# A selective scan on 8 cores: new slot tables, a table for Y's products, U's halves joined, first dt rows ahead of the bulk

## The diff under test

The slot tables are written anew. U of both halves waits for the second addition, and its four products alternate between the halves. The products DT and the two exponentials go by tables of leads in half slots, whose values keep their places; Y's products go by such a table too, with places from half a slot ahead of the old one to two slots behind it. At the start SyncE loads U's rows of four steps, waits for the dt rows of the first half unit, then loads the rows of four more steps and the rest. `EVICTED` is empty, so `ER` isn't used.

```diff
-PE_LATE = {"xm0": 2, "xm1": 4, "z0": 7, "z1": 7, "dt0": 8, "dt1": 8, "bt": 9, "bc": 10, "xt": 12}
+PE_LATE = {"xm0": 0, "xm1": 2, "z0": 6, "z1": 7, "dt0": 8, "dt1": 8, "bt": 9, "bc": 9, "xt": 10}
...
-            "ln": 15, "mid_xb": 19, "hi_dt": 23, "mid_dt": 24}
+            "ln": 14, "mid_xb": 16, "hi_dt": 19, "mid_dt": 21}
...
-POOL_LATE = {"w": 16, "r1_xb0": 16, "r1_xb1": 19, "cl0": 19, "cl1": 20, "lo_xb0": 23, "lo_xb1": 24, "r1_dt": 24,
-             "lo_dt": 25}
+POOL_LATE = {"w": 13, "r1_xb0": 14, "r1_xb1": 17, "cl0": 17, "cl1": 19, "lo_xb0": 20, "lo_xb1": 20, "r1_dt": 21,
+             "lo_dt": 24}
...
+PE_DT0 = [6, 6, 6, ...]
+PE_DT1 = [4, 4, 4, ...]
+PE_Y = [-3, -2, -3, -3, -3, -1, -4, -2, -1, -3, -1, -1, -1, -1, -1, -1, -5, -3, -5, -3, -2, -5, -5, -4, -2, -3, -6,
+        -4, -5, -5, -3, -2]
+ACT_A0 = [5, 5, 5, ...]
+ACT_A1 = [3, 3, 3, ...]
+EVICTED = []
...
+def due(leads, now):
+    return [T for T in range(max(now // 2 - 4, 0), min(now // 2 + 9, SEQ)) if 2 * T - leads[T % TU] == now]
...
-            load_rows(0)(0, first=True, q1=FIRST_Q, loaded=first_rows)
-            load_rows(0)(0, first=True, q0=FIRST_Q)
+            load_rows(0)(0, first=True, q1=FIRST_Q, loaded=first_rows[0])
+            sp.wait_ge(decay_rows[0][0], 16 * NB * PARTS)
+            load_rows(0)(0, first=True, q0=FIRST_Q, q1=2 * FIRST_Q, loaded=first_rows[1])
+            load_rows(0)(0, first=True, q0=2 * FIRST_Q)
...
-                for e in range(HALVES):
-                    pe.wait_ge(h_done, HALVES * T + e + 1)
-                    for g in range(PH):
+                pe.wait_ge(h_done, HALVES * (T + 1))
+                for g in range(PH):
+                    for e in range(HALVES):
...
+            def scan_products(now):
+                for T in due(PE_Y, now):
+                    scan_y(*divmod(T, TU))
+                for T in due(PE_DT1, now):
+                    scan_dt(T, 1)
+                for T in due(PE_DT0, now):
+                    scan_dt(T, 0)
...
                     scan_u(m * TU + t + 1)
-                    if t:
-                        scan_y(m, t - 1)
-                    elif m:
-                        scan_y(m - 1, TU - 1)
-                    scan_dt(m * TU + t + AHEAD, 1)
-                    scan_dt(m * TU + t + AHEAD + 1, 0)
+                    scan_products(2 * (m * TU + t))
...
+                    scan_products(2 * (m * TU + t) + 1)
```

More of the change, by code:

```diff
@@ L46 @@
 A_RING, U_RING = 4, 2
-AHEAD = 2
+E_RING = 4
 LORA_ROWS = 4 * S
@@ L73 @@
 }
-PE_EARLY = {"embT": 23, "h0": 24, "xnT": 31}
-PE_LATE = {"xm0": 2, "xm1": 4, "z0": 7, "z1": 7, "dt0": 8, "dt1": 8, "bt": 9, "bc": 10, "xt": 12}
[L83 to L87, removed]
@@ L88 @@
-ACT_LATE = {"xnT": 1, "xm": 7, "cv0": 7, "silu": 8, "dtx": 9, "na": 10, "e": 10, "bc": 12, "xt": 13, "hi_xb": 14,
-            "ln": 15, "mid_xb": 19, "hi_dt": 23, "mid_dt": 24}
[L90 to L94, removed]
@@ L95 @@
-DVE_BACK = {"gate": 1, "h1": 9, "hn": 10, "columns": 13, "sm": 15, "qm": 28, "out": 31}
-DVE_HALF = {"gate": 17, "h1": 26, "hn": 30, "sm": 31}
-POOL_EARLY = {"gather": 11, "rs1": 30, "hres0": 30, "hres1": 30, "rs2": 30}
-POOL_LATE = {"w": 16, "r1_xb0": 16, "r1_xb1": 19, "cl0": 19, "cl1": 20, "lo_xb0": 23, "lo_xb1": 24, "r1_dt": 24,
-             "lo_dt": 25}
-POOL_BACK = {"rs": 10, "permute": 11}
-POOL_FILL = {"cs1": 5, "cs2": 12, "cs3": 22, "cs0": 27}
-POOL_HALF = {"rs": 28}
-SP_LATE = {"hi": 12, "mid": 12, "lo": 12, "hi_dt": 16, "mid_dt": 16, "lo_dt": 20, "rows0": 21, "decay0": 21,
-           "decay1": 21}
@@ L105 @@
-SP_NEXT = {"rows1": 7}
-LORA_SLOT = 12
+SP_LATE = {"hi": 12, "mid": 12, "lo": 23, "hi_dt": 25, "mid_dt": 26, "lo_dt": 29, "rows0": 31, "decay0": 31,
+           "decay1": 31}
+SP_NEXT = {"rows1": 2}
+POOL_EARLY = {"gather": 2, "rs1": 27, "hres0": 29, "hres1": 29, "rs2": 30}
+POOL_LATE = {"w": 13, "r1_xb0": 14, "r1_xb1": 17, "cl0": 17, "cl1": 19, "lo_xb0": 20, "lo_xb1": 20, "r1_dt": 21,
+             "lo_dt": 24}
+POOL_BACK = {"rs": 10, "permute": 12}
+POOL_FILL = {"cs1": 3, "cs2": 16, "cs3": 24, "cs0": 27}
@@ new lines @@
+POOL_HALF = {"rs": 28}
+ACT_EARLY = {"embT": 20, "h0": 24}
+ACT_LATE = {"xnT": 0, "xm": 7, "cv0": 7, "silu": 8, "dtx": 9, "na": 9, "e": 10, "bc": 11, "xt": 11, "hi_xb": 12,
+            "ln": 14, "mid_xb": 16, "hi_dt": 19, "mid_dt": 21}
+ACT_BACK = {"store": 0, "yT": 6, "hnT": 15, "hid0": 17, "hid1": 17, "hid2": 18, "hid3": 18, "hid4": 20, "hid5": 22,
+            "hid6": 22, "hid7": 23, "gelu": 25}
+ACT_HALF = {"yT": 21, "hnT": 31}
+DVE_EARLY = {"st1": 25, "xa": 26, "st2": 29, "xn": 30}
+DVE_LATE = {"carry": 3, "cv1": 8, "cv2": 8, "cv3": 8, "wl": 17, "dt": 19}
@@ new lines @@
+DVE_BACK = {"gate": 1, "h1": 9, "hn": 11, "columns": 15, "sm": 16, "qm": 28, "out": 31}
+DVE_HALF = {"gate": 18, "h1": 25, "hn": 30, "sm": 31}
+PE_EARLY = {"embT": 13, "h0": 23, "xnT": 30}
+PE_LATE = {"xm0": 0, "xm1": 2, "z0": 6, "z1": 7, "dt0": 8, "dt1": 8, "bt": 9, "bc": 9, "xt": 10}
+PE_BACK = {"yT": 4, "wo0": 7, "wo1": 7, "hnT": 12, "s": 15, "hid0": 16, "hid1": 16, "hid2": 17, "hid3": 17,
+           "hid4": 18, "hid5": 19, "hid6": 21, "hid7": 22, "q": 25, "out1a": 25, "out1b": 26, "out1c": 27,
+           "out1d": 27, "out0a": 28, "out0b": 29, "out0c": 29, "out0d": 30}
@@ new lines @@
+PE_HALF = {"yT": 20, "wo": 24, "hnT": 29, "s": 30}
+LORA_SLOT = 12
+PE_DT0 = [6, 6, 6, 6, 6, 6, 6, 6, 6, 6, 6, 6, 6, 6, 6, 6, 6, 6, 6, 6, 6, 6, 6, 6, 6, 6, 6, 6, 6, 6, 6, 6]
+PE_DT1 = [4, 4, 4, 4, 4, 4, 4, 4, 4, 4, 4, 4, 4, 4, 4, 4, 4, 4, 4, 4, 4, 4, 4, 4, 4, 4, 4, 4, 4, 4, 4, 4]
+PE_Y = [-3, -2, -3, -3, -3, -1, -4, -2, -1, -3, -1, -1, -1, -1, -1, -1, -5, -3, -5, -3, -2, -5, -5, -4, -2, -3, -6,
+        -4, -5, -5, -3, -2]
+ACT_A0 = [5, 5, 5, 5, 5, 5, 5, 5, 5, 5, 5, 5, 5, 5, 5, 5, 5, 5, 5, 5, 5, 5, 5, 5, 5, 5, 5, 5, 5, 5, 5, 5]
@@ L109, with all_due @@
+ACT_A1 = [3, 3, 3, 3, 3, 3, 3, 3, 3, 3, 3, 3, 3, 3, 3, 3, 3, 3, 3, 3, 3, 3, 3, 3, 3, 3, 3, 3, 3, 3, 3, 3]
+EVICTED = []
+EARLIEST = -16
 TAIL = {"yT": 1, "wo": 3, "hnT": 6, "s": 7}
+def due(leads, now):
+    return [T for T in range(max(now // 2 - 4, 0), min(now // 2 + 9, SEQ)) if 2 * T - leads[T % TU] == now]
+def all_due(leads):
+    assert sorted(T for now in range(EARLIEST, 2 * SEQ + 8) for T in due(leads, now)) == list(range(SEQ))
 def by_slot(slots, steps):
@@ L187, in build @@
         AR = sb("AR", [128, A_RING, PH * D])
+        ER = sb("ER", [128, E_RING, PH * D])
         HR = sb("HR", [128, H_RING, HALVES, PH * D])
@@ L231, in build @@
         dts_written = [[sem(f"dts_written_{par}_{h}") for h in range(T2)] for par in ("even", "odd")]
-        first_rows = sem("first_rows")
+        first_rows = [sem(f"first_rows_{i}") for i in range(2)]
         rl_loaded = [sem(f"rl_loaded_{h}") for h in range(T2)]
@@ L298, in dt_bank, with evicted, decay @@
             return DT[T % len(DT)]
+        def evicted(T):
+            return T % TU in EVICTED
+        def decay(T):
+            return ER[:, T % E_RING] if evicted(T) else dt_bank(T)[:, :]
         def u_bank(T, e):
@@ L393, in build @@
                         (B2P[:], b2), (SCL[:], row(scale, SCL))]
+        for leads in (PE_DT0, PE_DT1, PE_Y, ACT_A0, ACT_A1):
+            all_due(leads)
         block = ctx.enter_context(nc.Block())
@@ L897, in exp_pool @@
             def exp_pool(T):
-                if T >= SEQ:
+                if T == 0:
                     return
@@ L904, in exp_pool, with exp_second @@
                 f(AR[:, T % A_RING], dt_bank(T)[:, :], ACT.Exp, scale=ACOL[:, 0:1]).then_inc(a_ready[0], 1)
-            def exp_in_place(T):
-                if T >= SEQ:
+            def exp_second(T):
+                if T == 0:
                     return
                 act.wait_ge(dt_ready[1], T)
-                f(dt_bank(T)[:, :], dt_bank(T)[:, :], ACT.Exp, scale=ACOL[:, 0:1]).then_inc(a_ready[1], 1)
+                if evicted(T) and T > E_RING:
+                    act.wait_ge(v_done, T - E_RING)
+                f(decay(T), dt_bank(T)[:, :], ACT.Exp, scale=ACOL[:, 0:1]).then_inc(a_ready[1], 1)
             for t in range(TU):
@@ L949, in _, with exps @@
             act.wait_ge(back_loaded, 16 * len(BACK_WEIGHTS))
[L950 to L953, removed]
+            def exps(now):
+                for T in due(ACT_A1, now):
+                    exp_second(T)
+                for T in due(ACT_A0, now):
+                    exp_pool(T)
+            for now in range(EARLIEST, 0):
+                exps(now)
             for m in range(UNITS):
                 for t in range(TU):
+                    exps(2 * (m * TU + t))
                     if m:
@@ L965, in _ @@
                         run(EARLY, m + 2, t)
-                    exp_in_place(m * TU + t + AHEAD)
-                    exp_pool(m * TU + t + AHEAD + 1)
+                    exps(2 * (m * TU + t) + 1)
             first, second = range(UNITS - 1, TILES)
@@ L1145, in scan_step @@
                     dve.wait_ge(h_done, H_CREDIT + HALVES * T)
```

(24 more changed lines are left out.)

## The computation

```python
def step(h, inp):
    dt_t, xc_t, B_t, C_t = inp
    A_bar = jnp.exp(A * dt_t[..., None])
    h = A_bar * h + xc_t[..., None] * B_t[:, None, :]
    y_t = jnp.einsum('bdn,bn->bd', h, C_t) + xc_t * Dp
    return (h, y_t)
...
h = _L0_tok_ref(x, emb_table, proj_w)
h = h + _L0_attn_ref(_layernorm(h), ...)   # in-projection, conv, silu, softplus, the scan, gate, out-projection
h = h + _L0_ffn_ref(_layernorm(h), ...)    # 256 -> 1024 -> 256, gelu, and a product with 16 of the tokens
```

## Where the time went without the edit

| | |
|---|---|
| median of 3 runs | 823.41 us |
| profiled execution: its time, its slowest core's span | 827.42 us, 825.6 us |
| busy: PE, VectorE, ScalarE, GpSimd | 724.0, 618.1, 500.8, 485.7 us |
| PE products: DT, Y, U | 167.3, 171.6, 136.9 us |
| first scan step's U begins | 58.12 us |
| all 8 cores | 813.8 to 825.6 us |

### Profiler output for the unedited kernel

The page is one execution under the profiler, slowest core; times in us unless marked ns, Lnnn a source line. Parts: engine busy times, 40 slices in busy tenths (PEclk is TensorE's granted clock), DMA queues, the critical chain, the costliest instruction groups (busy, mean ns, idle before and its releaser), DMA issues. The chain is left out here.

```text
span 825.6 us, 15497 instructions; the slowest of 8 cores (813.8 to 825.6 us)
## 1 busy us (share of the span) xinstructions
PE 724.0 (88%) x5138; PEld 366.4 (44%) x5138; DVE 618.1 (75%) x1323; ACT 500.8 (61%) x833; POOL 485.7 (59%) x682
## 2 busy tenths in 40 slices
PE   1716989598999999999989998999999999989898
PEld 0502422154544543554554554454454554325467
DVE  2144888698769986899778987898679975798641
ACT  1423766376664877478656877487837866456632
POOL 4153578456856586557766686558746675565420
PEclk9956978699989999999999999999989998989899
DMA  6173014510163014411243024401342116300000
GB/s 171 56 152 59 4 30 95 74 16 22 44 111 54 7 30 99 66 33 33 65 76 57 4 59 95 60 14 33 92 62 44 30 32 109 56 2 1 1 13 14
DMA packets 62119, 42.83 MB, mean 52 GB/s; under 512 B 25832, under 2 KB 57744, under 8 KB 60704
## 3 DMA queue, kind: packets, MB, share of 16 engines
q1 hardware_dynamic: 58312, 36.54, 23.5%
q10 hardware_dynamic: 3216, 4.79, 2.0%
q0 software_dynamic: 512, 0.53, 0.3%
HBM read 22.37 MB, written 19.40 MB: 51 GB/s over the span
## 5 line engine op out<-in xcount | busy, mean ns | idle before, releaser
L664 POOL TENSOR_TENSOR V<-AR,HR 128x256 f32<-128x256 f32 x510 | 368.0, 743 | 241.4 <-DVE HR L1153 217.0
L726 ACT ACTIVATE DT<-DT,ACOL 128x512 f32<-128x512 f32 x255 | 168.2, 660 | 214.7 <-PE DT L1427 213.3
L1153 DVE TENSOR_TENSOR HR<-V,U 128x256 f32<-128x256 f32 x512 | 193.1, 415 | 60.8 <-PE U L1409 39.9
L1146 DVE TENSOR_TENSOR V<-DT,HR 128x512 f32<-128x512 f32 x255 | 175.7, 689 | 70.7 <-ACT DT L726 61.7
L1427 PE MATMUL DT<-DTR,SEL 128*128 128x512 bf16 x510 | 167.3, 402 | 31.8 <-DMA DTR<-rows_x 19.9
L726 ACT ACTIVATE AR<-DT,ACOL 128x512 f32<-128x512 f32 x255 | 173.3, 680 | 22.2 <-PE DT L1427 21.9
L1158 DVE TENSOR_TENSOR HR<-V,U 128x512 f32<-128x512 f32 x256 | 174.3, 681 | 0.0
L1447 PE MATMUL Y<-HR,CS 128*32 128x256 f32 x2048 | 171.6, 408 | 0.0
L1409 PE MATMUL U<-RM,LS 18*128 18x256 bf16 x1024 | 136.9, 282 | 16.7 <-DVE HR L1153 6.9
L1427 PEld LDWEIGHTS DT<-DTR,SEL 128*128 128x128 bf16 x510 | 33.5, 98 | 154.5 <-issue 78.9
L1409 PEld LDWEIGHTS U<-RM,LS 18*128 18x128 bf16 x1024 | 39.4, 93 | 132.5 <-issue 54.0
(11 more groups left out here) (143 smaller groups left out, 749.7 us busy)
## 6 DMA issues: line engine op xcount, KB each, us to landing
RM<-rows_x SPq DMA_DIRECT2D x60, 144.0 KB
LS<-rows_b SPq DMA_DIRECT2D x60, 72.0 KB
rows_x<-HI SPq DMA_DIRECT2D x16, 192.0 KB, 2.3
rows_x<-MID SPq DMA_DIRECT2D x16, 192.0 KB, 2.3
rows_x<-LO SPq DMA_DIRECT2D x16, 192.0 KB, 2.3
DTR<-rows_x SPq DMA_DIRECT2D x90, 32.0 KB, 7.0
W<-in_w ACTq DMA_DIRECT2D x2, 1024.0 KB, 7.7
rows_b<-HI SPq DMA_DIRECT2D x16, 96.0 KB, 2.2
```

Of the source, the lines that this page charges most:

```text
L664: tt(V[:, 0, cols], AR[:, T % A_RING, cols], HR[:, (t - 1) % H_RING, 0, cols], ALU.mult).then_inc(v_pool_done, 1)
L726: return nc.scalar.activation(dst, src, func, **kw)
L1146: tt(V[:, 1], dt_bank(T)[:, :], HR[:, (t - 1) % H_RING, 1], ALU.mult).then_inc(v_done, 1)
L1153: tt(HR[:, t % H_RING, 0, cols], V[:, 0, cols], u_bank(T, 0)[:, cols], ALU.add).then_inc(h_pool_done if g == 0 else h_done, 1)
```

## On the chip

New time over old: 0.9637, so faster.

The changed kernel takes 794.75 us (median of 5 runs) against 824.59 us of the kernel before: ratio 0.9637, 95% interval 0.9621 to 0.9653, 29.8 us less. The profiled execution's slowest core has a span of 791.7 us; the cores lie between 784.3 and 791.7 us. The profiled execution of the kernel before (827.42 us) was its slowest of five, so the two spans differ by 33.9 us, 4 more than the medians, and so do sums over stretches.

The account below looks back on a forecast made before the run. The prediction took the arrival of dt rows at the start, then the order of TensorE's queue, to bound the kernel; 7 + 2 + 8 = 17 us took 823.4 to 806 us, range 791 to 817.

Parts of the forecast that it names:

- the start: Kernel start: with bulk loads held back, the first dt rows land near 61 us, taking about 7 us off.
- the steady scan: Steady scan: most Y products come after dt; about a tenth of 72 us of waits, 8 us, to be won.
- Unit 1's dt rows: TensorE's 9.54 us idle before 156.20: new tables put the rows' last part one slot earlier, worth some 2 us.
- Joining U: U of both halves together gives TensorE little: the pair that released Y starts no earlier than before.
- stretches full of background products can't gain: Steady scan: TensorE is busy 88% of the span, and such stretches can't gain; only about a tenth counted.
- The way to the other side: Steady scan: first-half U and late Y delay VectorE's additions 0.1 us in 255 steps, 25 us, giving 839; slower 0.08.

## Afterwards

### Why the prediction was right about the direction and too small in size

The prediction forecast 806 us, 17 us less than before: 7 for the start, 2 for a later wait for dt rows and 8 for the steady scan. The kernel took 794.75 us, 29.8 less. Three products of TensorE matter: U is the input term that VectorE adds to the state, DT the spread dt rows that become the decays, Y the output. The 256 steps run in 8 units of 32 slots, and the slot tables place the background work.

**What made the kernel faster.** Of the 29.8 us, 7.0 are the start: with the dt rows put back behind the bulk loads the kernel took 801.75 us against 794.75. The other 22.8 us belong to the new slot tables and Y's new places together, and to neither alone: with Y put back the kernel took 831.28 us, with the tables put back 825.81, and the kernel before 824.59, although both had the faster start (first steps of 4.3 and 4.5 us against 12.6). A unit in which the clock stayed full shows the same without the clock: 89.8 us before, 91.5 with the new places of Y and old tables, 90.3 with new tables and Y at its old place, 87.9 with both. VectorE's two large waits tell why. Summed from 205 us to some 10 us before the scan's end, for the second exponential and for U, they were 40.1 and 34.2 us before, 19.1 and 52.8 with the tables put back, 26.1 and 42.7 with Y put back, and 5.3 and 20.6 with both changed. One part alone moved the wait from the exponential to U; only both took it away. With the tables put back, U stood behind late Y products in TensorE's list, such as two steps' Y while VectorE waited 1.10 us.

**The start, 7 us: right, its landing time in part by luck.** The prediction had the first dt rows land near 61 us, some 3 us after their last issue, once no bulk stood ahead of them; no row stood behind the 3 us. TensorE took them up at 60.72 instead of 68.00: the issues ended 1 us later than before, and only 1.5 us passed from there. With the bulk put back ahead it was 67.78. No wait for the small second load is in the trace, and the 7.0 us went through to the end whole.

**Unit 1's dt rows, 2 us: right that they come off, too small.** The wait of 9.54 us is gone. Slots 29 and 30 of unit 0 fell from 13.4 to 6.2 us. Later units, which had no such wait, took about 9.7 (9.4 to 10.1) there before, so about 3.7 of the 7.2 us were the wait, an estimate; the rest is the tables' better spread, as those units fell to about 6 us too.

**Joining U gives nothing: right.** With U split by halves again the kernel took 794.78 us, 0.03 more. Yet the reported busy time of U was 126.6 us split and 102.4 joined. The Trainium skill's page "Perfetto Trace Analysis", section "Tensor Engine Instruction (MATMUL, LD_WEIGHTS)", says that TensorE's reported end is computed and not observed. No run here shows how the end is found; they show that 24.2 us less of reported busy time were worth nothing.

**The steady scan, 8 us: the step that failed.** It was mis-sized, and half its reason was wrong. Less the 3.7 us of unit 1's dt rows, some 19 of the 22.8 us are left for it. The prediction said that Y would fill TensorE's waits for the second addition, and took about a tenth of those and VectorE's waits for the second exponential, 72 us together (a tenth is 7.2, not 8). TensorE's waits were not filled: they read 56.8 us against 32.2, and with U split by halves, at the same time of the kernel, 34.5. What went was VectorE's wait for the second exponential, 40.1 to 5.3 us, and part of that for U, 34.2 to 20.6. By the order of the lists, Y stands ahead of a slot's dt products for 9 of a unit's 32 steps, where it did for all 32 before, and Y is out of some slots crowded with background products; which of the two counts more was not tested. Also, "stretches full of background products can't gain" was wrong: the second half of the unit, which holds most of them (17.8 of 27.2 us of TensorE's busy time on them in unit 4), gave all of the gain at full clock (48.9 to 46.6 us), by moving work between slots.

**The clock, missed.** The prediction had no term for it. The granted clock of units 1 to 7 was between 0.90 and 1.00 before and between 0.96 and 1.00 after. Taking each unit's shortfall from 1.00 as time at 0.50 (units 2, 3 and 5, not shown, had 0.98, 1.00 and 0.96 before, 1.00, 1.00 and 0.98 after), half clock covers 47 us before and 14 after. Seven units at 1.9 us make about 14 of the 22.5 us that units 1 to 7 gave in the two profiles; the other 9 lie mostly in the units whose clock rose, an estimate, since those units' own slots changed too. The clock is not the whole: with the tables put back, half clock covers 14 us as well, yet units 1 to 7 took 639.4 us against 613.5. That the clock costs time here is shown: in the kernel with Y at its old place TensorE idled 1.72 us for gelu, the clock fell to 0.50, and slot 26 took 7.7 us; seven useless products in that idle time brought it to 5.2, and the kernel from 831.28 to 822.11 us. The Trainium skill's page "TensorE: Matmul & The Clock Gate", section "A second HAM failure mode: psum-queue depth-cycling", describes a kernel, cycling through PSUM banks, in which frequent short idle times between groups of products make the clock swing between its two levels. The trace here agrees in unit 3, where the clock fell to 0.50 behind the 1.72 us, and not in unit 4, where it stayed at 1.00 behind the same idle time.

**The way to the other side.** It was that late Y and the joined U hold up VectorE's additions, for 839 us. In the changed kernel they don't: VectorE's wait for U fell from 34.2 to 20.6 us. But late Y does hold them up where the tables don't fit: with the tables put back that wait was 52.8 us, and a unit at full clock took 1.7 us more than before the change.

Open stays how much of the 22.8 us is order and how much is clock. Which stretch falls to half clock changes between units of one run, and no run held the clock at 1.00 throughout.

### What to carry to other kernels

When engines work through fixed lists in order, the places of the background work and those of the loop's own products are one choice: changing either alone was worse than changing neither (90.3 and 91.5 us in a unit at full clock against 89.8), both together better (87.9). Take the few loads that everything waits for ahead of the bulk, and let the bulk wait for them. Ask which idle time TensorE's clock falls behind; what a wait costs there is more than its length.

### What the runs showed that was not expected

- More work made a kernel faster: seven added products of 512 columns in each of six units took it from 831.28 to 822.11 us, by keeping the granted clock up.
- The same idle time need not lower the clock: 1.72 us ahead of the same products left it at 1.00 in unit 4 and at 0.50 in unit 3 of one execution, and the 16 products took 1.07 and 1.93 us.
- The new Y places of the first 16 slots changed nothing at full clock (41.3 against 41.4 us), yet the kernel without them took 8.5 us more, with unit 0 at a mean clock of 0.73 instead of 0.84. Whether the clock made it is not shown.
